# Another order of the start of an attention kernel, up to its first exponential

### Which function is being tuned?

```python
mod = (silu(c) @ wmod).reshape(1, 6, 1, 128)
sa, ca, ga, sb, cb, gb = (mod[:, i] for i in range(6))
ga = sign(ga) * maximum(abs(ga), 0.25)           # gb likewise
h = layernorm(x) * (1 + ca) + sa                 # x: 1 x 2048 x 128
q, k, v = split(h @ W_qkv)                       # 16 heads of 64
attn = softmax(q @ k.T / 8) @ v
x = x + ga * (attn @ W_out)
h = layernorm(x) * (1 + cb) + sb
x = x + gb * experts(h)                          # top 2 of 8, hidden 256
```

### What does the change do?

The turned tokens are rounded earlier on ScalarE, with whole copies, key weights and value roundings behind them. The eight first maxima stand ahead of `m0` and `m1` on TensorE. `start_queries(1)` and `later_modulation` go from ahead of the first scores to behind those of steps 0 and 1. The value roundings of chunks 1 to 3 go behind the first exponential (chunk 1 to GpSimd). `c_wide` is made earlier. The banks, and the waits on them, are given out anew.

```diff
@@ -78,15 +78,16 @@
 CONST_WOUT = CONST_RANK + 2
 
 
-START_FILLS = {"mods": 0, "bk_first": 4, "own": 2, "z0": 0, "m_first": 5, "q0": 7, "bk0": 6, "z1": 1, "z2": 2, "m0": 0, "z3": 3,
-               "m1": 2, "q1": 6}
-START_TAKES = ("mods", "bk_first", "own", "m_first", "z0", "q0", "whole0", "bk0", "z1", "whole1", "z2", "whole2", "z3", "m0",
+START_FILLS = {"mods": 0, "bk_first": 4, "own": 2, "z0": 0, "m_first": 5, "q0": 7, "bk0": 6, "z1": 1, "z2": 2, "z3": 3, "m0": 1,
+               "m1": 6, "q1": 6}
+START_TAKES = ("mods", "bk_first", "own", "m_first", "z0", "q0", "z1", "whole0", "z2", "z3", "whole1", "bk0", "whole2", "m0",
                "whole3", "m1", "q1")
 
 EARLY_UNITS = 2
 
-START_AUX = (AUX, AUX + 1, START_FILLS["z1"])
-MODS2_BANK = START_FILLS["q1"]
+START_AUX = (AUX, AUX + 1, START_FILLS["z0"])
+TURN_BANK = START_FILLS["m0"]
+MODS2_BANK = START_FILLS["q0"]
 
 IDLE_BANKS, IDLE_WORK = (START_FILLS["z3"], START_FILLS["q1"]), (14, 4, 2)
 
@@ -204,6 +205,7 @@
         filled = sem("filled")
         act_took, dve_took = sem("act_took"), sem("dve_took")
         zv_high_ok, zv_low_ok = sem("zv_high_ok"), sem("zv_low_ok")
+        zv_rounded = sem("zv_rounded")
         aux_filled, aux_taken = sem("aux_filled"), sem("aux_taken")
         later_filled = sem("later_filled")
         later_act, later_dve = sem("later_act"), sem("later_dve")
@@ -271,7 +273,8 @@
             work = ends + work if ("turn", 1) in ends else work + ends
             return work
 
-        aux = [("max", u) for u in range(START_UNITS + EARLY_UNITS)] + [("turn", 0)]
+        aux = [("max", u) for u in range(START_UNITS)] + [("turn", 0)]
+        aux += [("max", u) for u in range(START_UNITS, START_UNITS + EARLY_UNITS)]
         for s in range(STEPS):
             aux += [work for work in step_aux(s) if work not in aux]
         aux_no = {work: n for n, work in enumerate(aux)}
@@ -310,7 +313,7 @@
         def aux_bank(work):
 
             if work == ("turn", 0):
-                return psum[:, START_AUX[2], :]
+                return psum[:, TURN_BANK, :]
             n = ring.index(work)
             return psum[:, AUX + n % 2 if n >= START_UNITS else START_AUX[n % len(START_AUX)], :]
 
@@ -476,7 +479,10 @@
             def values_low(n):
 
                 tiles = slice(4 * n, 4 * n + 4)
-                pool.wait_ge(zv_high_ok, n + 1)
+                if n == 1:
+                    pool.wait_ge(zv_rounded, 1)
+                else:
+                    pool.wait_ge(zv_high_ok, max(n, 1))
                 pool.tensor_tensor(zv_low[:, tiles, :], z_aug[:, tiles, :], zv_high[:, tiles, :].bitcast(F32), ALU.subtract
                                    ).then_inc(zv_low_ok, 1)
 
@@ -489,9 +495,15 @@
             for n in range(KEY_CHUNKS):
                 chunk_root(n)
             pool.wait_ge(normed["dve"], len(norm_tiles["dve"]))
+            def values_high(n):
+
+                tiles = slice(4 * n, 4 * n + 4)
+                pool.wait_ge(normed["act"], len([t for t in norm_tiles["act"] if t < 4 * (n + 1)]))
+                pool.tensor_copy(zv_high[:, tiles, :], z_aug[:, tiles, :]).then_inc(zv_rounded, 1)
+
             for n in range(KEY_CHUNKS):
                 tokens_low(n)
-                values_low(n)
+            values_low(0)
 
             def split_own():
 
@@ -513,6 +525,8 @@
 
             split_own()
             split_query_keys(1)
+            values_high(1)
+            values_low(1)
 
             gate, sign, size = gate_rows[:, :], gate_sign[:, :], gate_size[:, :]
 
@@ -536,6 +550,8 @@
             for n, s in enumerate(POOL_LOW):
                 low_part(pool, "pool", s)
                 gate_step(n)
+                if s + 1 < KEY_CHUNKS:
+                    values_low(s + 1)
             split_query_keys(2)
             pool.wait_ge(x_in[0], 16)
             pool.tensor_copy(y[:, :, :], x[:, 0:QT, :]).then_inc(y_ok, 1)
@@ -703,6 +719,9 @@
 
             normalise(0)
             modulation()
+            act.wait_ge(consts, 1)
+            act.wait_ge(silu_c_ok, 1)
+            act.activation(c_wide[:, :], ones[:, :], ACT.Copy, scale=silu_c[:, 1:2]).then_inc(c_wide_ok, 1)
             act.wait_ge(zeroed, 1)
             key_weights(slice(0, 1), filled_by("bk_first")[:, 0:P], act_took)
             bank = filled_by("own")
@@ -711,26 +730,18 @@
             normalise(1)
             turned_tokens(0)
             start_queries(0)
+            turned_tokens(1)
             whole_copy(0)
-            values_high(0)
-            key_weights(slice(1, 4), filled_by("bk0")[:, 0:3 * P], act_took)
-            turned_tokens(1)
-            whole_copy(1)
             normalise(3)
             turned_tokens(2)
+            turned_tokens(3)
+            whole_copy(1)
+            key_weights(slice(1, 4), filled_by("bk0")[:, 0:3 * P], act_took)
             whole_copy(2)
-            values_high(1)
-            act.wait_ge(consts, 1)
-            act.wait_ge(silu_c_ok, 1)
-            act.activation(c_wide[:, :], ones[:, :], ACT.Copy, scale=silu_c[:, 1:2]).then_inc(c_wide_ok, 1)
-            turned_tokens(3)
-            values_high(2)
             query_key_weights(slice(1, 2), filled_by("m0")[:, 0:2 * P], act_took)
             whole_copy(3)
-            values_high(3)
-            later_modulation()
             query_key_weights(slice(2, 4), filled_by("m1"), act_took)
-            start_queries(1)
+            values_high(0)
 
             def take_later(work):
 
@@ -787,8 +798,13 @@
                 if s >= SLOTS:
                     act.wait_ge(valued, s - SLOTS + 1)
                 act.copy(p_high[:, s % SLOTS, :], probs[:, s % 2, :]).then_inc(high_ok, 1)
+                if s == 0:
+                    start_queries(1)
                 if s == 1:
+                    later_modulation()
                     values_modulation()
+                if 2 <= s < KEY_CHUNKS:
+                    values_high(s)
                 g, t = divmod(s, STEPS_G)
                 if t == LAG and g > 0:
                     take_sums(STEPS_G * g - 1)
@@ -1013,11 +1029,10 @@
 
             for u in range(START_UNITS):
                 maximum(u)
-            maximum(START_UNITS)
             for h in range(2):
                 take_low(0, slice(HALF * h, HALF * (h + 1)))
             negative_rows(0)
-            for u in range(START_UNITS + 1, START_UNITS + EARLY_UNITS):
+            for u in range(START_UNITS, START_UNITS + EARLY_UNITS):
                 maximum(u)
 
             def second_norm(t, n):
@@ -1041,7 +1056,7 @@
                         maximum(which)
                     else:
                         negative_rows(which)
-                    if s == n == 0:
+                    if s == 1 and n == 0:
                         take_low(1)
                     if n == 1 and s >= 1 and s - 1 not in POOL_LOW:
                         low_part(dve, "dve", s - 1)
@@ -1240,6 +1255,7 @@
             def later_modulation():
 
                 bank = psum[:, MODS2_BANK, :]
+                pe.wait_ge(dve_took, dve_takes.index("q0") + 1)
                 pe.wait_ge(wmod_in[1], 16)
                 pe.wait_ge(c_wide_ok, 1)
                 for n, part in enumerate((3, 4)):
@@ -1283,7 +1299,7 @@
                 if u < START_UNITS:
                     pe.wait_ge(act_took, act_takes.index(f"z{c}") + 1)
                 if u == len(START_AUX) - 1:
-                    pe.wait_ge(act_took, last_take("z1"))
+                    pe.wait_ge(act_took, last_take("z0"))
                 col = g * BANK + b * P
                 pe.matmul(aux_bank(work), q_high[:, col:col + P], zt_high[:, BANK * c:BANK * (c + 1)], start=True, stop=True
                           ).then_inc(aux_filled, 1)
@@ -1292,6 +1308,8 @@
 
                 work = ("turn", n)
                 wait_aux(work)
+                if n == 0:
+                    pe.wait_ge(act_took, act_takes.index("m0") + 1)
                 pe.wait_ge(max_ok, n + 1)
                 if n < 2:
                     for i in range(QT):
@@ -1317,8 +1335,7 @@
 
                 n = later.index(work)
                 if n == 0:
-                    pe.wait_ge(act_took, len(act_takes))
-                    pe.wait_ge(dve_took, len(dve_takes))
+                    pe.wait_ge(mods2_taken, 1)
                 elif work == LAST_OUT:
                     pe.wait_ge(aux_taken, UNITS)
                     pe.wait_ge(neg_ok, len(turns))
@@ -1366,25 +1383,20 @@
             maximum(0)
             maximum(1)
             turn_tokens(2)
+            maximum(2)
+            maximum(3)
+            turn_tokens(3)
+            for u in range(4, START_UNITS):
+                maximum(u)
             bank = fill("m0")
             pe.wait_ge(wq_in[1], 16)
             pe.wait_ge(act_took, act_takes.index("bk0") + 1)
             query_key_weights(bank, range(1, 2)).then_inc(filled, 1)
-            maximum(2)
-            maximum(3)
-            turn_tokens(3)
-            maximum(4)
-            maximum(5)
```

(17 more changed lines are left out.)

### What did one profiled run look like?

One profiled execution on the slowest core, in us unless ns is written; L12 is line 12 of the kernel. 1 busy time (PEld: TensorE's weight loads), 2 busy tenths in 40 slices (PEclk: granted clock), 3 DMA queues, 4 the chain that ended last, 5 costly groups with the idle time before them and its releaser, 6 DMA issues.

```text
span 275.3 us, 5260 instructions; the slowest of 8 cores (274.7 to 275.8 us)
## 1 busy us (share of the span) xinstructions
PE 267.5 (97%) x1487; PEld 230.5 (84%) x1487; DVE 203.8 (74%) x352; ACT 175.3 (64%) x221; POOL 101.1 (37%) x155
## 2 busy tenths in 40 slices
PE   7969999999999999999999999999999999999996
PEld 7847999988788888888888878888888889998885
DVE  5957967586878588868888898788978645476771
ACT  2694965567656667567656765666666777665761
POOL 7679695950020000000000999999200000024510
PEclk9999999999999999999999999999999999999999
DMA  6930000000000000000057000000000000000000
GB/s 158 271 92 0 0 2 0 4 0 2 0 1 0 2 0 1 3 0 0 2 212 246 4 0 0 0 4 0 1 2 0 1 2 0 2 0 4 0 1 19
DMA packets 3874, 7.16 MB, mean 26 GB/s; under 512 B 620, under 2 KB 2440, under 8 KB 3464
## 3 DMA queue, kind: packets, MB, share of 16 engines
q1 hardware_dynamic: 3560, 6.70, 8.5%
q10 hardware_dynamic: 288, 0.13, 0.2%
HBM read 6.69 MB, written 0.13 MB: 25 GB/s over the span
## 4 chain that ended last, share of the span: by engine, by line
PE 91%; DVE 2%; ACT 2%; issue 2%; DMA 1%; POOL 1%; DVEq 0%; ACTq 0%; POOLq 0%
PE psum L1414 11%; PE psum L1456 11%; PE psum L1415 11%; PE psum L1411 11%; PE psum L1446 11%; PE psum L1447 11%; PE psum L1288 10%; PE psum L1361 3%; PE psum L1520 1%; PE psum L1523 1%; PE psum L1521 1%; PE psum L1539 1%; PE psum L1349 1%; DMA x<-x_dram 1%; PE psum L1184 1%
## 5 line engine op out<-in xcount | busy, mean ns | idle before, releaser
L943 DVE TENSOR_REDUCE max_parts<-psum 128x1 f32<-128x512 f32 x128 | 87.2, 689 | 34.7 <-PE psum L1288 31.9
L784 ACT ACTIVATE probs<-psum 128x1024 f32<-128x1024 f32 x63 | 64.7, 1028 | 62.5 <-PE psum L1415 58.7
L378 DVE TENSOR_TENSOR p_low<-probs,p_high 128x1024 fp32r<-128x1024 f32 x58 | 73.3, 1265 | 10.4 <-ACT p_high L789 9.3
L789 ACT CAST p_high<-probs 128x1024 fp32r<-128x1024 f32 x63 | 66.3, 1052 | 9.0 <-PE psum L1456 0.4
L1411 PE MATMUL psum<-q_low,zt_high 128*128 128x512 f32 (+1 forms) x160 | 58.1, 363 | 0.0
L1414 PE MATMUL psum<-q_high,zt_high 128*128 128x512 f32 (+1 forms) x160 | 55.8, 349 | 0.6 <-DVE q_high L959 0.6
L1415 PE MATMUL psum<-q_high,zt_low 128*128 128x512 f32 (+1 forms) x160 | 55.6, 347 | 0.0
L1446 PE MATMUL psum<-p_high,zv_high 128*128 128x512 f32 (+1 forms) x160 | 53.5, 347 | 0.0
L1447 PE MATMUL psum<-p_high,zv_low 128*128 128x512 f32 (+1 forms) x160 | 53.4, 347 | 0.0
L1288 PE MATMUL psum<-zt_high,q_high 128*128 128x512 f32 x128 | 50.8, 402 | 1.6 <-ACT zt_high L684 1.0
L1456 PE MATMUL psum<-p_low,zv_high 128*128 128x512 f32 (+1 forms) x160 | 40.5, 351 | 0.0
(11 more groups left out here) (162 smaller groups left out, 312.5 us busy)
## 6 DMA issues: line engine op xcount, KB each, us to landing
w<-w_dram SPq DMA_DIRECT2D x3, 1024.0 KB, 7.6
x<-x_dram SPq DMA_DIRECT2D x4, 256.0 KB, 4.2
wv<-wv_dram SPq DMA_DIRECT2D x1, 512.0 KB, 9.5
wout_pairs<-wout_dram SPq DMA_DIRECT2D x2, 256.0 KB, 9.6
wmod<-wmod_dram SPq DMA_DIRECT2D x1, 256.0 KB, 6.4
wk<-wk_dram SPq DMA_DIRECT2D x1, 256.0 KB, 7.9
wq_t<-wq_t_dram SPq DMA_DIRECT2D x1, 256.0 KB, 7.8
wk<-wk_dram SPq DMA_DIRECT2D x1, 192.0 KB, 6.5
```

What stands on the lines that cost most here:

```text
L378: engine.tensor_tensor(p_low[:, s % SLOTS, :], probs[:, s % 2, :], p_high[:, s % SLOTS, :].bitcast(F32), ALU.subtract).then_inc(low_ok[by], 1)
L784: act.activation(probs[:, s % 2, :], psum[:, SCORE + 2 * (s % 2):SCORE + 2 * (s % 2) + 2, :] .rearrange("p a n -> p (a n)"), ACT.Exp, scal ...
L789: act.copy(p_high[:, s % SLOTS, :], probs[:, s % 2, :]).then_inc(high_ok, 1)
L943: dve.tensor_reduce(max_parts[:, g % 2, n:n + 1], aux_bank(work), AX_X, ALU.max).then_inc(aux_taken, 1)
```

### What were the times without the change?

| | before |
|---|---|
| median of 3 runs | 277.73 us |
| profiled execution, its own time | 277.65 us |
| its span, slowest core | 275.8 us |
| TensorE busy | 267.5 us, 97% |
| VectorE busy | 203.8 us, 74% |
| ScalarE busy | 175.3 us, 64% |
| GpSimd busy | 101.1 us, 37% |
| chain of waits, share of TensorE | 91% |
| TensorE busy from 15 to 20 us | 3.81 us |
| TensorE busy from 20 to 25 us | 4.16 us |
| TensorE busy from 25 to 30 us | 4.39 us |
| TensorE busy from 30 to 35 us | 5.00 us |
| granted clock, all cores | 1.000 |

### What happened to the run time?

New time over old: 0.9957, so close to no change.

The changed kernel takes 276.75 us (median of 10 runs) against 277.82 us for the kernel before (median of 9 runs beside it). In a few executions of some kernels, one of the kernel before among them (314.35 us), the time is 20 us and more longer, mostly with the cores of one die at a lower granted clock, and these are left out of every median, ratio and span here. The ratio is 0.9957, with a 95% interval of 0.9939 to 0.9974: about 0.4% faster. The profiled execution took 276.73 us, and its slowest core spans 275.0 us, 0.8 us less than before. All cores have a granted clock of 1.000.

The account below looks back on a forecast made before the run. A chain over three engines bounds the kernel before the first exponential, TensorE behind it. An earlier first high product gains 3.5 us, moved work costs 1.8 us, new waits 0.2 us: 276.2 us, range 275.5 to 276.9 us.

Parts of the forecast that it names:

- a chain over three engines: Before the first exponential: TensorE is not the bound but waits on three engines in turn; afterwards the waits are almost wholly TensorE.
- the last rounding of turned tokens: ScalarE, start of the kernel: rounding the last tile moves from 20.10 us to about 17.6 us.
- Row and first high product: Ahead of the first scores: the 0.41 us row, then the first q_high product at about 22.3 us, 3.5 us earlier.
- VectorE's reductions: From about 15.6 us: eight of 0.63 us each, 5.1 us, with half a microsecond of gaps, ending near 21.0 us.
- the step from there to the first high product: From near 21.0 us: small reduction, transpose, subtraction of the low part and 0.41 us row, up to about 22.3 us.
- the modulation and the queries of the second group: TensorE work of 0.8 us and about 1.0 us, now behind the first scores where TensorE is full: gives back 1.8 us.
- filled gaps ahead of the row: TensorE before the first scores: second modulation (0.8 us) and second group's queries (about 1.0 us) had occupied gaps there.
- each result is wanted one or two steps of some 4 us later: First steps: extra work on ScalarE, VectorE and GpSimd is not needed until later, so little of it should show.
- small new waits: An allowance of 0.2 us, taken off the forecast gain of 1.7 us.
- The way to the other side: Weights or other work ahead of the transposed row on TensorE hold it in place: 279.5 us; chance of slower 0.05.
- the first term: Ahead of the first scores: the first q_high product comes 3.5 us earlier, at about 22.3 us instead of 25.78 us.

Follow-up runs that it names:

- the new order alone: The changed kernel with the second modulation and the second group's queries put back ahead of the transposed row: 277.58 us, ratio 0.9993 to the kernel before.

### Why was the prediction right in its direction and size, and where it missed?

Forecast were 276.2 us, 275.5 to 276.9 us; measured were 276.75 us, a ratio of 0.9957 (0.9939 to 0.9974).

The main cause: the negated row of the first maxima is ready sooner, so the first high score product starts 22.63 us into the span instead of 25.78 us, counted from the turning of the first tokens 3.27 us sooner. TensorE works almost without idle time from there on, so that time is gained, less what was moved behind it (1.60 us) and less a new wait for VectorE (0.71 us).

Point by point:

- Held: before the first exponential a chain over three engines is the bound, behind it TensorE. The time follows TensorE's idle time: counted on TensorE up to step 3 the change saves 0.97 us, and the median fell by 0.98 us from the 277.73 us of the kernel before. The medians of all the kernels measured follow the same count within 0.2 us.
- Nearly held: the last rounding of turned tokens was put at 17.6 us and came at 18.06 us, since ScalarE waited 0.39 us for TensorE to turn them. Row and first high product were put at 3.5 us earlier and came 3.15 us earlier. VectorE's reductions were the limit up to their end, as said: the last six of the eight run without a gap from 17.15 us and end at 20.88 us, where about 21.0 us were forecast (the forecast's own terms, 15.6 us, 5.1 us and half a microsecond of gaps, make 21.2 us). What came out longer is the step from there to the first high product: 1.75 us where 1.3 us were set. In it VectorE waits 0.23 us for the transposes, which stand behind the products of query and key weights on TensorE; this is read from the trace, and no run moves them.
- Held: the modulation and the queries of the second group are the same work behind the scores as ahead of them. They were put at 1.8 us there. When only these two were moved in the kernel before, the part behind the first high product grew by 1.60 us. What did not hold in full is that they had filled gaps ahead of the row: with them gone from there, the first high product came 1.05 us sooner.
- Failed: "each result is wanted one or two steps of some 4 us later, so I expect little of it to show", with 0.2 us for small new waits. The change gives GpSimd the subtraction `zv_low` of chunk 1 just when VectorE computes its first `p_low`. That took 2.26 us instead of 1.22 us, the next reduction was late, and TensorE stood idle. With GpSimd's subtraction held back until `p_low` was done, `p_low` took 1.21 us, the stretch behind the first high product was 0.71 us shorter, and the kernel took 276.04 us. The step asked when each result is wanted, and not what two engines do to each other while they run.
- The way to the other side that the forecast named, that other work in TensorE's order holds the row where it was, is no empty one. With modulation and queries left ahead of the row and the rest changed, VectorE waited 2.53 us for the transposes, and the kernel took 277.58 us, ratio 0.9993 (0.9971 to 1.0015). The change escapes it by the deferral, but for the 0.23 us above.

The sum comes out as 3.27 us less, 1.60 us for the moved work and 0.71 us for the wait, a net 0.97 us, where 1.5 us were forecast. Of the 0.5 us between them nearly all is the wait (0.71 us where 0.2 us were set aside); that the first term came 0.23 us short and the moved work 0.2 us cheap cancels out, which is luck. So is part of the first term: it was worked out for VectorE alone, with no account of what the moved work had cost ahead of the row.

What the prediction did not see is that the two halves need each other. The forecast put the whole earlier row down to the order of ScalarE. But the new order alone saves 0.97 us ahead of the first high product. The deferral alone, with the queries and the modulation moved and nothing else, saves 1.05 us there while it costs 1.60 us behind it (278.30 us, ratio 1.0018, 0.9997 to 1.0039). Two chains lead to the row: rounding, maxima and reductions over ScalarE and VectorE, and the work written ahead of the transposes on TensorE. Shortening one leaves the other. Shortening both saves 3.27 us, and the moved 1.60 us pay only then.

### What carries over to other kernels?

Where several engines meet in one value, list the chains that lead to it and the work that stands ahead of it in each engine's order; a change to one of them is worth only the distance to the next. Work moved from an idle stretch into a full one costs its whole length, so it must release more than that ahead. And when small jobs are moved to GpSimd, look at what VectorE runs at that moment: not a later deadline but the overlap can be the price, and one wait that keeps the two apart can be cheaper than none.

### What did the runs show of the hardware?

In these traces a VectorE subtraction with both inputs in SBUF does not run side by side with a subtraction or rounding on GpSimd: who starts later stands still until the other ends, and its record is longer by about that time. VectorE's `p_low` (1.21 us alone) took 2.26 us when GpSimd's `zv_low` had started 0.12 us before it (and 1.91 us in the kernel with the new order alone, where `zv_low` had 0.8 us left to run), and GpSimd's `p_low` (2.39 us alone) took 3.37 us behind VectorE's. The same is seen late in the changed kernel, where GpSimd splits the expert weights, on the timelines of VectorE and GpSimd:

```profile
170.51 1.72 DVE L381 TENSOR_TENSOR p_low<-probs,p_high 128x1024 fp32r<-128x1024 f32 x1
```

```profile
170.06 0.39 POOL L585 CAST w_high<-w 128x256 fp32r<-128x256 f32 x1
170.41 0.73 POOL L589 TENSOR_TENSOR w_low<-w,w_high 128x256 fp32r<-128x256 f32 x1
171.10 1.39 POOL L585 CAST w_high<-w 128x256 fp32r<-128x256 f32 x1
```

`p_low` starts inside a subtraction of GpSimd that ends at 171.1 us, and takes 0.5 us longer than alone; the rounding issued next on GpSimd takes 1.39 us instead of 0.39 us, since `p_low` runs until 172.2 us. These stalls cost TensorE nothing there: it is busy for the full 40.00 us from 160 to 200 us. A VectorE subtraction with one input in PSUM shows no such stall: `q_low` took 0.69 us at 27.30 us in the changed kernel, beside GpSimd's subtraction and rounding, which took their usual 1.28 and 0.61 us. It took 0.69 us too in the kernel with only the work moved, where GpSimd stood idle beside nearly all of it.

The Trainium skill, page "SBUF — State Buffer", section "Who interferes with whom", says that "a DVE instruction with two SBUF inputs contends with a GpSimd instruction that reads SBUF", that the shared ports are an exclusive lock, and that the order of issue decides who blocks. The traces agree, with 2.26 us against 1.21 us on one side and 3.37 us against 2.39 us on the other.
